# The gate of 24 slots computed from tanh with two fused VectorE instructions

## What was changed

In slots below `TIGHT`, ScalarE writes tanh(x/2) in place of exp(-x). VectorE computes (tanh(x/2) + 1) * x with one instruction and multiplies the result by 0.5 and by the second half with another; before, it added 1, took the reciprocal, and made the two products with four instructions. Each instruction of the chain waits for the one before through a semaphore.

```diff
@@ scalar, slot(j) @@
                 if j < TIGHT:
-                    nc.scalar.activation(silu[:, j % 2, :], hid_place(j)[:, 0:HID], ACT.Exp, scale=-1.0).then_inc(silu_ready, 1)
+                    nc.scalar.activation(silu[:, j % 2, :], hid_place(j)[:, 0:HID], ACT.Tanh, scale=0.5).then_inc(silu_ready, 1)
                 else:
                     nc.scalar.activation(silu[:, j % 2, :], hid_place(j)[:, 0:HID], ACT.Silu).then_inc(silu_ready, 1)
@@ vector, gated(j) @@
-                nc.vector.tensor_scalar(silu[:, j % 2, :], silu[:, j % 2, :], 1.0, None, ALU.add).then_inc(gate_chain, 1)
-                dve.wait_ge(gate_chain, 3 * j + 1)
-                nc.vector.reciprocal(silu[:, j % 2, :], silu[:, j % 2, :]).then_inc(gate_chain, 1)
-                dve.wait_ge(gate_chain, 3 * j + 2)
-                nc.vector.tensor_tensor(silu[:, j % 2, :], silu[:, j % 2, :], hid_place(j)[:, 0:HID],
-                                        ALU.mult).then_inc(gate_chain, 1)
-                dve.wait_ge(gate_chain, 3 * j + 3)
-                nc.vector.tensor_tensor(hidden[:, j % 2, :], silu[:, j % 2, :], hid_place(j)[:, HID:2 * HID],
-                                        ALU.mult).then_inc(hidden_ready, 1)
+                nc.vector.scalar_tensor_tensor(out=silu[:, j % 2, :], in0=silu[:, j % 2, :], scalar=1.0, in1=hid_place(j)[:, 0:HID],
+                                               op0=ALU.add, op1=ALU.mult).then_inc(gate_chain, 1)
+                dve.wait_ge(gate_chain, j + 1)
+                nc.vector.scalar_tensor_tensor(out=hidden[:, j % 2, :], in0=silu[:, j % 2, :], scalar=0.5,
+                                               in1=hid_place(j)[:, HID:2 * HID], op0=ALU.mult, op1=ALU.mult).then_inc(hidden_ready, 1)
```

## The program it belongs to

```python
h1 = jnp.einsum('td,ehd->teh', xf, w1)
h3 = jnp.einsum('td,ehd->teh', xf, w3)
act = jax.nn.silu(h1) * h3
eout = jnp.einsum('teh,edh->ted', act, w2)
moe_out = jnp.einsum('ted,te->td', eout, combine)
shared = jax.nn.silu(xf @ sw1.T) * (xf @ sw3.T) @ sw2.T
return (moe_out + shared).reshape(bsz, seq_len, dim)
```

## Baseline

| | before |
|---|---|
| time, median of 3 runs | 774.06 us (769.44 to 774.10) |
| time of the profiled execution | 779.93 us |
| its span | 778.2 us |
| PE busy | 604.4 us (78%) |
| DVE busy | 551.7 us (71%) |
| POOL busy | 413.5 us (53%) |
| ACT busy | 275.9 us (35%) |
| chain that ended last, share of `silu L1313` | 2% |
| first start of L1313, last start | 450.8, 538.3 us |

### Profiler output for the unedited kernel

How to read it: one execution, slowest core, us unless ns; L and a number is a source line. 1 busy time by engine, 2 the same in 40 slices (tenths; PEclk the granted TensorE clock), 3 DMA queues, 4 the chain that set the end, 5 groups by cost and what they waited for, 6 DMA issues and landing times.

```text
span 778.2 us, 14318 instructions
## 1 busy us (share of the span) xinstructions
PE 604.4 (78%) x4020; PEld 436.6 (56%) x4020; DVE 551.7 (71%) x1895; ACT 275.9 (35%) x596; POOL 413.5 (53%) x643
## 2 busy tenths in 40 slices
PE   4828599898998988889886677766899999999200
PEld 3515265565655656556553355554787888888100
DVE  3317457687796876968767458678877888888595
ACT  0200236354463453634533244322433444444000
POOL 3313144354874957839566244315477655565475
PEclk9768989999999999999999699999999999999655
DMA  4073661856729458275488142223477555553495
GB/s 153 28 113 46 96 93 33 132 143 113 138 72 143 101 100 165 69 124 122 91 150 298 48 133 67 71 58 107 137 231 229 173 158 158 148 166 113 177 411 216
DMA packets 87661, 103.55 MB, mean 133 GB/s; under 512 B 14200, under 2 KB 77639, under 8 KB 87201
## 3 DMA queue, kind: packets, MB, share of 16 engines
q1 hardware_dynamic: 70833, 73.01, 41.1%
q0 software_dynamic: 11840, 24.98, 9.9%
q10 hardware_dynamic: 4912, 4.65, 2.2%
HBM read 59.57 MB, written 44.63 MB: 134 GB/s over the span
## 4 chain that ended last, share of the span: by engine, by line
PE 39%; DMA 17%; POOL 17%; DVE 12%; issue 5%; SPq 5%; ACT 2%; POOLq 0%; DVEq 0%; ACTq 0%
PE ex L788 11%; POOL expert_rows L1451 7%; PE pv L802 6%; DMA Ks<-qk_scratch 6%; DMA qk_scratch<-qkp 4%; SPq L386 4%; PE work L596 3%; DMA yc<-results 3%; PE work L774 3%; POOL P L1462 3%; PE mx L788 3%; DVE silu L1313 2%; POOL P L1465 2%; PE work L617 2%; PE pv L580 2%
## 5 line engine op out<-in xcount | busy, mean ns | idle before, releaser
L1535 POOL DMA_INDIRECT results<-scaled,place_i x108 | 105.4, 976 | 70.0 <-issue 51.1
L853 ACT ACTIVATE P<-ex 128x742 f32<-128x742 f32 x128 | 100.9, 788 | 86.3 <-PE ex L568 82.8
L1451 POOL DMA_INDIRECT expert_rows<-n,row_i x96 | 101.6, 1058 | 20.5 <-issue 19.6
L788 PE MATMUL ex<-w,rowsT 128*128 (+1 forms) x432 | 111.6, 381 | 1.0 <-DVE hidden L1307 0.8
L1462 POOL TENSOR_SCALAR_AFFINE_SELECT P<-P 128x256 f32<-128x256 f32 x128 | 52.3, 408 | 98.3 <-ACT P L853 97.5
L1102 DVE TENSOR_REDUCE nmax<-mx 128x1 f32<-128x371 f32 x128 | 68.5, 535 | 39.3 <-PE mx L547 39.2
L802 PE MATMUL pv<-w,hiddenT 128*128 (+1 forms) x264 | 79.5, 383 | 0.2 <-DVE scaled L1344 0.2
L788 PEld LDWEIGHTS ex<-w,rowsT 128*128 128x128 f32 x432 | 73.7, 190 | 7.3 <-issue 1.5
L964 ACT ACTIVATE rowsT<-work 128x256 f32<-128x256 f32 x132 | 50.6, 383 | 69.5 <-PE work L774 69.1
L1301 DVE COPY hiddenT<-mx 128x128 f32<-128x128 f32 x132 | 38.5, 291 | 42.7 <-PE mx L796 42.5
L596 PE MATMUL work<-convw,xT 128*128 128x256 f32 (+1 forms) x240 | 62.0, 410 | 6.4 <-DVE u L1110 5.9
(11 more groups left out here) (209 smaller groups left out, 1382.7 us busy)
## 6 DMA issues: line engine op xcount, KB each, us to landing
rows<-expert_rows SPq DMA_DIRECT2D x108, 134.5 KB, 2.2
yc<-results SPq DMA_DIRECT2D x24, 512.0 KB, 10.6
qk_scratch<-qkp SPq DMA_DIRECT2D x16, 556.5 KB, 5.8
Qs<-qk_scratch SPq DMA_DIRECT2D x96, 92.8 KB, 3.6
Ks<-qk_scratch SPq DMA_DIRECT2D x96, 92.8 KB, 5.7
w<-w_in SPq DMA_DIRECT2D x3, 2176.0 KB
expert_rows<-n SPq DMA_DIRECT2D x24, 128.0 KB
rows<-expert_rows SPq DMA_DIRECT2D x24, 128.0 KB, 2.4
```

The costliest lines, as they stand in the source:

```text
L788: mm = pe.matmul(hid_place(j), rowsT[:, j % 2, 128 * c:128 * (c + 1)], w13[:, c, bass.ds(expert[n], 1), :].rearrange("p a h -> p (a h)") i ...
L853: nc.scalar.activation(P[:, h % 8, :, :], ex[:, :, 0:T], ACT.Exp).then_inc(exp_done, 1)
L1451: nc.gpsimd.indirect_dma_start(out=expert_rows, out_offset=bass.IndirectOffsetOnAxis(ap=row_i[0:ROWS[t], n:n + 1], axis=0), in_=n2[0:ROWS[ ...
L1535: nc.gpsimd.indirect_dma_start(out=results, out_offset=bass.IndirectOffsetOnAxis(ap=place_i[:, u:u + 1], axis=0), in_=scaled[:, u, :], in_ ...
```

## Measured

The kernel now needs 3.1% less time.

| | before | changed |
|---|---|---|
| time, median of 4 runs each | 773.89 us (769.44 to 774.10) | 748.15 us (746.69 to 751.56) |
| profiled execution | 779.93 us | 746.69 us |
| its span | 778.2 us | 744.9 us |
| DVE busy in the span | 551.7 us | 523.0 us |
| DVE instructions | 1895 | 1847 |

The changed kernel takes 0.9685 of the time of before, 95% interval 0.9642 to 0.9727: 25.7 us less by the medians.

The account below looks back on a forecast made before the run. The prediction took the 24 slots as a closed loop in which TensorE waits for VectorE's hidden tile. First part 14 us plus second part 9.5 us made 23.5 us less, so 750.5 us, range 743 to 760 us.

Parts of the forecast that it names:

- What bounds the stage: 24 slots beside the last batch's attention: TensorE waits for VectorE's hidden tile, sharing one PSUM bank; it stood 22.2 us.
- The prices: Per slot, addition (0.22 us) and reciprocal (0.95 us) go, 1.17 us; fused instructions 0.29 us each; 28.1 us at most.
- First part, 14 us: First part of the 24 slots, 61.0 us long: TensorE has only 16.8 us idle to give, so 14 us counted.
- Second part, 9.5 us in full: Second part of the 24 slots, 28.0 us long: eight slots limited by VectorE give 9.5 us in full.
- Later slots simply start earlier: Slots after the 24: limited by TensorE's own work, they only start earlier.
- The strongest counter-case, 784 us: Some 15 slots: tanh outside exp's table set, two 1.28 us loads each, about 38 us added; slower by over 1%: 0.04.

## Afterwards

### Why the prediction was right, and what in it was off

The prediction was 750.5 us, 23.5 us less; measured are 748.15 us and 25.7 us less by the medians, 24.0 us in the trace of the 24 slots that the change touches.

**The main cause.** The reciprocal, 0.953 us in each of 24 slots, was part of a closed loop that TensorE waited in: matmul into one PSUM bank, ScalarE's function, VectorE's chain, next matmul. With the reciprocal alone left out of the kernel before, the 24 slots took 68.3 us in place of 87.5, 19.2 of the 24.0 us that the whole change gave. With the addition alone left out they took 82.5 us, 5.0 us less, at a lower granted clock (0.95 and 0.91 in the two parts, where the kernel before had 0.97 and 1.00). The cleanest measure is one plain slot at clock 1.00: 3.45 us before, 2.46 without the reciprocal, 3.18 without the addition, 2.20 with the whole change. 0.99 + 0.27 us is the 1.25 us of the change, and nothing is left for tanh or for the fusing itself: tanh took 278 ns where the exponential took 277, and the fused instructions 280 and 287 ns where the products took 287.

**What bounds the stage (TensorE waits for the hidden tile): right.** That wait fell from 22.2 to 2.4 us.

**The prices (1.17 us a slot out, 0.29 us for a fused instruction): right, but for the hand-offs.** The two hand-offs that go with the two instructions were named and put at nothing; the plain slot gave 1.25 us, so they are worth 0.08 us together. 24 times 1.17 us is 28.1 us, of which 24.0 arrived.

**Where the two parts meet.** The prediction cut the stage at 512 us. The nearest gate instruction starts at 510.7 us, and by it the first part gave 15.1 us and the second 9.0 us, against 14 and 9.5 us predicted (eight times 1.17 us is 9.4). Cut at the attention's last raw output, at 505.7 us, they gave 13.5 and 10.5 us.

**First part, 14 us: right in size, loose in its reason.** It was argued that TensorE had only its idle time to give, spread over the whole part. The slots show it more sharply. In three of the intervals from gate to gate TensorE was already busy throughout with 38 to 47 matmuls, and they took 10.86 us before and after: there the change gave nothing. The plain ones gave 1.25 us each. And TensorE's busy time is not a fixed floor: in a plain slot its 14 matmuls were busy 2.19 us of 3.45 before and 2.19 us of 2.20 with the change, but 1.95 us of 1.95 with the chain one more instruction shorter, all at clock 1.00. A busy time read from a stage in which an engine waits, or only just no longer waits, is not a hard floor for the stage.

**Second part, 9.5 us in full: right in size (9.0), only partly in its reason.** It was put down to VectorE as the limit. Had VectorE been the limit throughout, a kernel with a reciprocal of the same size left on VectorE, but outside the chain, would have gained nothing there; yet the part that begins at 505.7 us before fell from 32.0 to 27.1 us with it, and a plain slot of the stage to 2.47 us, against 2.46 us with the reciprocal gone. So the chain's length sets the plain slots. Only in the last four intervals does VectorE come near to being the limit: they took 16.4 us before, 15.5 us with the reciprocal moved out of the chain and 12.0 us with it gone. Over the 24 slots the move gave 10.6 us and the removal 19.2 us. Up to 1.7 of the 8.6 us between them are a lower granted clock (0.93 against 0.96 in the first part), an estimate; most of the rest is VectorE's time, since the routing, the attention's division and the copies of the same slots stand in its queue ahead of the next chain. 3.5 us of it are in the last four intervals, where VectorE was busy 14.6 of 15.5 us.

**Later slots simply start earlier: right.** From the first Silu to the last expert matmul 182.6 us passed in place of 184.2, and the tail took 53.7 in place of 53.8 us.

**The strongest counter-case, 784 us: right that it did not come, but priced too high.** It said that tanh would cost two table loads in each of some 15 slots. The Trainium skill, ScalarE: Activation LUTs, section "Table sets: the hidden batching unit", puts tanh into exp's set; the trace agrees, with four table loads of 1.283 us in the whole program both before and after, and none at the tanh. With Silu in these slots and the exponentials beside them, 27 loads of 1.283 us stood there, and the 24 slots took 79.3 us, 21.5 us more than with the same VectorE chain and no loads. Loads of 34.7 us cost 21.5 us, since ScalarE had idle time in its loop (1.6 of the 21.5 us lie behind the last load, at a lower clock). By that, tanh in another set would have put the kernel near 748 + 21.5 = 770 us, an estimate from these two numbers: about the time of before, not 784 us.

### What to carry to other kernels

Where a single buffer makes producer and consumer alternate, add up the whole loop, and look first for the one instruction in it that is out of proportion: here a reciprocal of 953 ns among neighbours of 219 to 287 ns on the same tile. Rewrite the function so that this instruction falls away, with an equivalent that stays in the activation table already loaded, before thinking of fusing or of hand-offs. And when one of the loop's engines also serves other work, taking an instruction off the chain but leaving it on the engine brings only part of the gain, here 10.6 of 19.2 us. Compare such kernels slot by slot as well: the slots in which another engine is busy throughout gave nothing here (10.86 us before and after), and a sum over the stage hides that.

### What the runs showed of the hardware

- A table load on ScalarE took 1.283 us, and the activation behind it began at once: one started at 471.31 us, and the Silu behind it at 472.61 us. A change of table cost 1.30 us in all there. The Trainium skill, ScalarE: Activation LUTs, section "What ACT_TABLE_LOAD costs", gives the load as about 1283 ns, which agrees, and adds a drain of about 1380 ns to every switch; in this timeline no such gap stands before the load (the copy ahead of it ended at 471.29 us) or after it, and the measurement decides.
- The granted clock of TensorE differed between runs in this stage, and no relation to the changes is shown. In the first part it was 0.97 before, 0.96 in the changed kernel, 0.96 with the reciprocal left out, 0.95 with the addition left out, 0.93 with the reciprocal moved behind the hidden tile, 0.99 with one fused instruction only and 0.93 with Silu. In the second part of the kernel without the addition it was 0.91, and the same 101 matmuls then took 21.85 us in place of 19.48 us at 1.00. Differences of 1 to 2 us in such a stage can't be read without that column.
- TensorE's busy time for the same work depends on how it is fed, at the same clock of 1.00: the 14 matmuls of a plain slot were busy 2.19 us when the slot took 3.45 or 2.20 us, and 1.95 us when it took 1.95 us.
- A reciprocal on VectorE took 953 ns on a 128 x 128 float32 tile, where adding a constant to the same tile took 219 ns and a product with a PSUM operand 287 ns.
